# Residual rows of the second layer kept in DRAM instead of turned back by matmuls

### What is the reference?

```python
x = x + layernorm(attn(layernorm(x), Wq, Wk_down, Wv_down, Wk_up, Wv_up, Wo))
x = x + layernorm(ffn(layernorm(x), W_base, b_base, W_router, A, B))
# ffn: x @ W_base.T + b_base + mixture of two of eight low-rank experts (rank 16)
# x: 4 x 2048 x 4096 float32
```

### What does the change do?

All eight tiles' rows are stored to `xk` after the first block. S1 of the second block waits for these stores and moves behind the evictions of tiles 4 to 7; S2 moves behind T1. In the end the rows come back by halves of a tile (128x2048, 512 KB) into a ring of three places, one load after every second output store; `pe_back` and its calls go, the last loop's products use four banks in place of two, and the staging places of the output go from seven to six.

```diff
-        self.xk_h = nc.dram_tensor("xk", [128, D], BF16, kind="Internal").ap()
+        self.xk_h = nc.dram_tensor("xk", [8, 128, D], BF16, kind="Internal").ap()
...
-        self.XK = at("XK", 4096, BF16, K + 65536)
+        self.XK = [at(f"XK{i}", 2048, BF16, off) for i, off in enumerate((K + 65536, K + 69632, W + 3 * 4096))]
...
-        k = n % 7
+        k = n % 6
...
+    def load_rows(self, e, j):
+
+        e.dma_start(out=self.XK[j % 3][:], in_=self.xk_h[j // 2][:, 2048 * (j % 2):2048 * (j % 2 + 1)]).then_inc(self.l_xkr[j % 3], 16)
...
         e.wait_ge(self.s_add, 32)
-        e.dma_start(out=self.xk_h[:], in_=self.AU[:, 4096 * 7:4096 * 8]).then_inc(self.l_xk, 16)
+        for t in range(8):
+            e.dma_start(out=self.xk_h[t], in_=self.AU[:, 4096 * t:4096 * (t + 1)]).then_inc(self.l_xk, 16)
...
-        e.wait_ge(self.l_xk, 16)
+        e.wait_ge(self.l_xk, 128)
         e.wait_ge(self.s_bn3, 8 + 16 * NG)
-        e.dma_start(out=self.XK[:], in_=self.xk_h[:]).then_inc(self.l_xkr, 16)
+        self.load_rows(e, 0)
+        self.load_rows(e, 1)
+        e.wait_ge(self.s_sw, 56 * NG)
+        self.load_rows(e, 2)
         for n in range(32):
             t, k = divmod(n, 4)
             e.wait_ge(self.s_sum, n + 1)
-            e.dma_start(...).then_inc(self.l_out[n % 7], 16)
+            e.dma_start(...).then_inc(self.l_out[n % 6], 16)
+            if n % 2 == 1 and n // 2 + 3 < 16:
+                self.load_rows(e, n // 2 + 3)
...
         for t in range(8):
-            b = 4 + t % 2
-            if t < 2:
+            b = 4 + t % 4
+            if t < 4:
                 e.wait_ge(self.s_save, 24 * NG - 4 + t + 1)
             else:
-                e.wait_ge(self.s_fu, 8 + t - 2 + 1)
+                e.wait_ge(self.s_fu, 8 + t - 4 + 1)
             for u in range(8):
...
-                if u in (1, 2) and t >= 2:
-                    self.pe_back(e, t - 2, u + 1)
-                if t == 7 and u >= 4:
-                    self.pe_back(e, 6, u - 4)
-                elif t >= 1 and u in (4, 6):
-                    self.pe_back(e, t - 1, u // 2 - 2)
...
     def dve_sum(self, e, t, k):
         n, off = 4 * t + k, 4096 * t + 1024 * k
+        j = n // 2
+        if n >= 6:
+            e.wait_ge(self.l_out[n % 6], 16 * (n // 6))
+        if k % 2 == 0:
+            e.wait_ge(self.l_xkr[j % 3], 16 * (j // 3 + 1))
...
-        e.tensor_tensor(out=self.stage(n), in0=self.FU[:, off:off + 1024], in1=self.PP[BACK[n % 3]][:], op=ALU.add).then_inc(self.s_sum, 1)
+        rows = self.XK[j % 3][:, 1024 * (k % 2):1024 * (k % 2 + 1)]
+        e.tensor_tensor(out=self.stage(n), in0=self.FU[:, off:off + 1024], in1=rows, op=ALU.add).then_inc(self.s_sum, 1)
...
-        self.dve_s(e, 1, "S1")
-        self.dve_s(e, 1, "S2")
         for t in range(4, 8):
             self.dve_lora(e, t, 0, TD[t])
+        e.wait_ge(self.l_xk, 128)
+        self.dve_s(e, 1, "S1")
         self.dve_t(e, NG, "T1")
-        e.wait_ge(self.l_xk, 16)
+        self.dve_s(e, 1, "S2")
```

More of the change, by code:

```diff
@@ L61 @@
 UPB = (0, 1, 6, 7)
-BACK = (0, 1, 3)
 def x_item(n):
@@ L217, in __init__ @@
         self.STG = at("STG", 4096, F32, M)
-        self.OUT = at("OUT", 4096, F32, W)
+        self.OUT = at("OUT", 3072, F32, W)
         self.XQR = at("XQR", 4096, F32, W + 8 * 4096)
@@ L242, in __init__ @@
         self.l_own = [sem(f"l_own{i}") for i in range(8)]
-        self.l_out = [sem(f"l_out{i}") for i in range(7)]
+        self.l_out = [sem(f"l_out{i}") for i in range(6)]
         self.l_at = [sem(f"l_at{i}") for i in range(3)]
         self.l_sp = [sem(f"l_sp{i}") for i in range(4)]
-        self.l_first, self.l_xk, self.l_xkr = [sem(f"l_first{i}") for i in range(2)], sem("l_xk"), sem("l_xkr")
+        self.l_first, self.l_xk, self.l_xkr = [sem(f"l_first{i}") for i in range(2)], sem("l_xk"), [sem(f"l_xkr{i}") for i in range(3)]
         self.l_copy = sem("l_copy")
@@ L278, in __init__ @@
         self.s_agg3, self.s_std3, self.s_sc3, self.s_ya, self.s_yv = sem("s_agg3"), sem("s_std3"), sem("s_sc3"), sem("s_ya"), sem("s_yv")
-        self.s_back, self.s_sum = sem("s_back"), sem("s_sum")
+        self.s_sum = sem("s_sum")
     def bk(self, b, off=0, n=512, rows=128):
@@ L661, in sync @@
             e.wait_ge(self.s_sum, n + 1)
-            e.dma_start(out=self.out_h[128 * t:128 * (t + 1), 1024 * k:1024 * (k + 1)], in_=self.stage(n)).then_inc(self.l_out[n % 7], 16)
-        for n in range(25, 32):
-            e.wait_ge(self.l_out[n % 7], 16 * (n // 7 + 1))
+            e.dma_start(out=self.out_h[128 * t:128 * (t + 1), 1024 * k:1024 * (k + 1)], in_=self.stage(n)).then_inc(self.l_out[n % 6], 16)
+            if n % 2 == 1 and n // 2 + 3 < 16:
+                self.load_rows(e, n // 2 + 3)
+        for n in range(26, 32):
+            e.wait_ge(self.l_out[n % 6], 16 * (n // 6 + 1))
     def pe_spread(self, e, s):
@@ L1068, in pe_lora @@
                  start=False, stop=True).then_inc(self.s_lora, 1)
[L1070 to L1082, removed]
     def pe_layer(self, e):
@@ L1941, in dve_sum @@
         n, off = 4 * t + k, 4096 * t + 1024 * k
[L1942 to L1954, removed]
-        e.tensor_tensor(out=self.stage(n), in0=self.FU[:, off:off + 1024], in1=self.PP[BACK[n % 3]][:], op=ALU.add).then_inc(self.s_sum, 1)
+        j = n // 2
[3 more added lines that the diff above has]
+            e.wait_ge(self.l_xkr[j % 3], 16 * (j // 3 + 1))
+        if t < 7:
+            e.wait_ge(self.s_ya, 2 * t + k // 2 + 1)
+        elif k == 0:
+            e.wait_ge(self.s_yv, 1)
+        else:
+            e.wait_ge(self.s_ya, 14 + k)
+        rows = self.XK[j % 3][:, 1024 * (k % 2):1024 * (k % 2 + 1)]
+        e.tensor_tensor(out=self.stage(n), in0=self.FU[:, off:off + 1024], in1=rows, op=ALU.add).then_inc(self.s_sum, 1)
     def dve_layer(self, e):
@@ L1988, in dve_layer @@
                     self.dve_sum(e, t - 1, u // 2 - 2)
-            self.dve_lora(e, t, 7, 4 + t % 2)
+            self.dve_lora(e, t, 7, 4 + t % 4)
             e.wait_ge(self.s_bn3, 8 + 16 * NG + t + 1)
```

### What does the profiler show before the change?

The page is one execution under the profiler, slowest core; times in us unless marked ns, Lnnn a source line. Parts: engine busy times, 40 slices in busy tenths (PEclk is TensorE's granted clock), DMA queues, the critical chain, the costliest instruction groups (busy, mean ns, idle before and its releaser), DMA issues.

```text
span 1807.5 us, 39040 instructions; the slowest of 8 cores (1792.0 to 1807.5 us)
## 1 busy us (share of the span) xinstructions
PE 1723.0 (95%) x13512; PEld 1147.9 (64%) x13512; DVE 994.6 (55%) x1993; ACT 724.3 (40%) x1147; POOL 137.1 (8%) x265
## 2 busy tenths in 40 slices
PE   5999999998999999999589999999999999999997
PEld 2444555555555555555355888888665688888854
DVE  0499865554555554554226444434583766565567
ACT  2454456665666666665451111111375000100134
POOL 2101010000000000000000000001010110110100
PEclk9999999999999999999799999999999999999999
DMA  9995564544443454433834555557998556555866
GB/s 150 169 150 82 176 110 79 98 73 92 73 95 71 97 95 74 95 63 69 176 104 94 110 104 105 102 109 165 270 279 163 100 102 116 109 109 103 174 232 257
DMA packets 126893, 225.58 MB, mean 125 GB/s; under 512 B 43760, under 2 KB 80752, under 8 KB 124912
## 3 DMA queue, kind: packets, MB, share of 16 engines
q0 software_dynamic: 37008, 125.91, 42.0%
q1 hardware_dynamic: 53856, 88.77, 15.0%
q10 hardware_dynamic: 35840, 8.40, 2.7%
HBM read 295.95 MB, written 44.06 MB: 188 GB/s over the span
## 4 chain that ended last, share of the span: by engine, by line
PE 86%; DMA 9%; ACTq 1%; issue 1%; ACT 1%; DVE 0%; POOL 0%; DVEq 0%; SPq 0%; POOLq 0%
PE ps L991 32%; PE ps L787 17%; PE ps L920 11%; PE ps L866 6%; PE ps L843 6%; PE ps L703 5%; DMA XO<-xt 3%; DMA AT<-ats 2%; DMA ATS<-ON 2%; DMA ats<-ATS 2%; PE ps L744 2%; ACTq L1215 1%; PE ps L1052 1%; ACT PRB L1242 1%; PE ps L811 1%
## 5 line engine op out<-in xcount | busy, mean ns | idle before, releaser
L1242 ACT ACTIVATE PRB<-ps,ST 128x512 bf16<-128x512 f32 (+2 forms) x640 | 407.1, 643 | 259.4 <-PE ps L843 233.5
L991 PE MATMUL ps<-RING,SX 128*128 128x256 bf16 x3072 | 341.9, 273 | 0.0
L991 PEld LDWEIGHTS ps<-RING,SX 128*128 128x128 bf16 x3072 | 300.1, 98 | 35.3
L866 PEld LDWEIGHTS ps<-KV,PRB 128*128 128x128 bf16 x2304 | 185.5, 99 | 154.5 <-issue 9.4
L787 PE MATMUL ps<-XO,RING 128*128 128x512 bf16 x960 | 264.9, 380 | 0.1
L843 PE MATMUL ps<-QT,KV 128*128 128x512 bf16 (+3 forms) x768 | 232.8, 330 | 20.3 <-ACT PRB L1242 19.9
L866 PE MATMUL ps<-KV,PRB 128*128 128x129 bf16 x2304 | 239.7, 223 | 0.9 <-DVE ON L1638 0.4
L787 PE MATMUL ps<-TQ,RING 128*128 128x512 bf16 x720 | 202.7, 386 | 0.0
L1621 DVE TENSOR_TENSOR PRB<-PRB,MSK 128x128 bf16<-128x128 bf16 x256 | 56.4, 223 | 169.8 <-ACT PRB L1242 168.9
L1759 DVE TENSOR_TENSOR RING<-RING 128x2048 bf16<-128x2048 bf16 x96 | 110.9, 1218 | 66.6 <-PE ps L991 66.6
L991 PE MATMUL ps<-RING,X3T 128*128 128x256 bf16 x1152 | 132.1, 273 | 0.0
(11 more groups left out here) (210 smaller groups left out, 1842.6 us busy)
## 6 DMA issues: line engine op xcount, KB each, us to landing
RING<-wq POOLq DMA_DIRECT2D x64, 512.0 KB, 5.9
RING<-wo POOLq DMA_DIRECT2D x64, 512.0 KB, 8.2
RING<-wb POOLq DMA_DIRECT2D x64, 512.0 KB, 8.6
u<-SPL SPq DMA_DIRECT2D x40, 256.0 KB, 6.7
out<-OUT SPq DMA_DIRECT2D x17, 512.0 KB, 4.1
XT<-xt POOLq DMA_DIRECT2D x16, 512.0 KB, 24.7
XQR<-xq SPq DMA_DIRECT2D x16, 512.0 KB, 12.7
STG<-xq SPq DMA_DIRECT2D x16, 512.0 KB, 12.5
```

The lines of the kernel that those rows point to most:

```text
L866: ins = e.matmul(out=self.bk(b, PVO[blk], 129), lhsT=self.PRB[:, pb + off + 128 * k:pb + off + 128 * k + 128], rhs=self.KV[g % 2][:, vt:vt ...
L991: ins = e.matmul(out=self.bk(b, 0, 256), lhsT=lhs, rhs=self.RING[:, col:col + 256], start=(what in ("M2", "M1", "P5") and j == 0), stop=(j ...
L1242: e.activation(out=self.PRB[:, pb:pb + tot], in_=self.bk(J % 2, 0, tot), func=AF.Exp, bias=self.st(24 + h % 3), scale=ISQ).then_inc(self.s ...
```

### How long did it take before?

| what | value |
|---|---|
| time, median of 3 | 1816.73 us (1811.71 to 1827.42) |
| the profiled execution | 1809.08 us, span of its slowest core 1807.5 us |
| busy PE / DVE / ACT | 1723.0 (95%) / 994.6 (55%) / 724.3 us (40%) |
| chain that ended last | PE 86%, DMA 9% |
| HBM | read 295.95 MB, written 44.06 MB |
| mean `dve_sum`, rows from PSUM (L1955) | 1211 ns (into OUT, 16 of them) |
| mean `dve_sum`, rows from SBUF (L1950) | 1220 ns (into STG, 3 of them) |

### What did the forecast say?

It took VectorE's and ScalarE's chain to set the last pass's pace even without the turning, with the DMA engines just over full. The sum was 1816.7 - 1 + 4 + 3 + 2.6, about 1825 us, range 1811 to 1844.

### Did it help?

The kernel now needs 1.3% more time.

The kernel after takes 1839.34 us (median of 10 runs) against 1814.66 us before (10 runs): ratio 1.0133, 95% interval [1.0091, 1.0174], so about 24 us slower. The ratio leaves out one much longer execution of each kernel (2124.22 and 1979.87 us), which ran in a slower state of the chip. The profiled execution took 1836.42 us, with a span of 1834.9 us on its slowest core (core 4 again).

A forecast was written before the change was run, and what follows sets the result against it.

The forecast's parts named there:

- Removing the turning gains 0 to 2 us: Final dense pass, second layer: 224 matmuls go, about 13 us of TensorE's time, yet only 0 to 2 us are gained.
- one late eviction: Final dense pass: VectorE starts evicting a tile 0.90 us after its closing product starts, taken as VectorE already coming late.
- The rows overfill the DMA engines in the last pass, 4 us: Last pass: traffic of 366 GB/s, just over full, builds a backlog of 2 to 6 us at the end; 4 taken.
- the capacity: DMA engines in the last pass: a share of 0.68 at 240 GB/s, so full is about 353 GB/s.
- The larger store costs 3 us on average: Before S1 overwrites the rows: 8.39 MB instead of 1.05 must land, around 1410 to 1425; about 3 us of harm.
- S1 and S2 behind the evictions: First column group: VectorE is delayed by 9 us, S3 ends near 1458, and the P7 sweep waits about 2.6 us.
- The clear slowdown: Store lands near 1440, sharing full engines with weight loads; S1 and P5 stall 12 us: about 1845 us; over 1% slower 0.28.

### Why was the prediction right in direction and short in size?

The prediction said 1825 us in a range of 1811 to 1844, most likely within 1%, with 0.28 for slower by over 1%; the kernel took 1839.34 us, 1.33% more than before. **The main cause is DMA traffic in two places where the DMA engines had little room: on the slowest core, storing all eight tiles' rows at once lengthened the first dense pass of the second layer (columns 0 to 511) by 11.9 us, and bringing them back beside the output stores lengthened the last pass (columns 3584 to 4095) by 9.0 us.** A further 4.8 us is the new order on VectorE. With only one tile stored, the old order, and row loads an eighth as large, the kernel took 0.999 of the time before (interval 0.9958 to 1.0021): these three are all of the loss. The prediction had named all three places, but its terms came to some 9 us where the medians differ by 24.7; that the range held the time is due to its width and not to the sum.

- *Removing the turning gains 0 to 2 us, since VectorE's chain sets the last pass.* Right in size. With an eighth of the turning matmuls left in the kernel before, the last pass went from 63.5 to 63.0 us; without any, and with hardly any bytes for rows, to 62.6. Without the turning TensorE took 7.12 us a tile instead of 8.91, some 12.5 us over seven tiles, and that bought next to nothing: its last product started 24.8 us ahead of VectorE's last statistics, against 3.3 before. The reason given was half of it. The prediction read one late eviction (0.90 us behind its closing product) as a sign that VectorE was behind already; but VectorE's step was 8.59 us beside TensorE's 8.91, and its lag shrank from 1.86 us at the second tile to 0.55 at the seventh. The two were nearly even, so taking work off one of them could not gain more than the small difference.
- *The rows overfill the DMA engines in the last pass, 4 us.* The mechanism was right; the term was less than half of what came: 9.0 us, or 9.9 against the 62.6 us of the pass with hardly any bytes for rows. The step that failed is the capacity: full was worked out in proportion, 240 GB/s at a share of 0.68 giving 353. Measured at a share of 1.01 to 1.03 it was 295 to 303 GB/s while TensorE was at work. The 3.15 MB that a tile needs then take an estimated 10.4 to 10.7 us, and VectorE's step, once rows came late, became 10.76 us. The share counts the time of packets, and a packet of the same size took longer: an estimated 0.20 us against 0.16, from the number of packets and the share of the engines' time that they took. An output store landed in about 4 us before, in 9.1 to 10.7 after. The Trainium skill's page "HBM Reference" (Specifications (TRN2)) gives a core about 358 GB/s as its share of the memory that two cores use together; by it 3.15 MB would take an estimated 8.8 us, and this trace stayed below that rate (295 to 325 GB/s from 1760 to 1820 us).
- *The larger store costs 3 us on average.* This is the term that was furthest off: 2.3 to 11.9 us by core, 7.3 on average, 11.9 on the slowest, and the slowest counts. The prediction asked when the store lands and whether S1, the first sum that VectorE writes over the stored rows, waits for it. All eight stores had landed by about 1407 us, and S1 started directly behind the evictions, at 1438.03 us. Weight loads entered the prediction only as something that would delay the store. What came was the reverse: weight loads landed in 28.6 us instead of 7.8, TensorE waited 8.4 us for them and 1.0 for a bias, and after the waits it ran at a mean granted clock of 0.91, 16 matmuls taking 5.18 us instead of 3.61. With one tile stored these waits were gone and the stage was back at 71.8 us. The Trainium skill's page "DMA: Bandwidth & Descriptors" (Queues, rings and completion order) says that a DMA engine takes turns packet by packet among the queues with work; by that rule a long burst in one queue slows the short loads of another, and the landing times agree.
- *S1 and S2 behind the evictions make the sweep P7 of the first column group wait 2.6 us.* Right in place (the wait was 2.95 us), short in cost: 4.8 us on the stage of the six groups. The first 16 products after the wait took 3.34 us instead of 1.91; the wait and this loss make 4.4 us. With the old order the groups took 317.5 to 319.0 us again.
- *The clear slowdown was priced as a late store that stalls S1 and the sweep P5, 1845 us.* That stall did not come; a similar total came from weights and rows.

Single repairs are clear in their stage and not in the whole time. With one tile stored the kernel took 1.0103 of the time before, with the old order 1.0117, with row loads an eighth as large 1.0074, against 1.0133 for the change as it was, and the intervals overlap, the last one barely. With one tile stored and with the old order the last pass was up to 4 us longer than in the profile of the change as it was, and the second layer of the slowest core began 2 to 8 us later. Whether the last pass pays back what is saved ahead of it, or that chip was slower in it, was not settled.

### What carries over to other kernels?

Before trading matmuls for memory traffic, compare the pace of the engine that evicts behind them with TensorE's own: if the two are nearly even, the matmuls are worth almost nothing. Do not scale a DMA share linearly to 1; take the rate from a stretch that is full with the same kind of traffic. Here that gave 295 to 325 GB/s in the last pass, not 353, and full stretches with weight loads moved 196 to 273. And price a burst by what else wants the DMA engines while it drains, on the slowest core, not by when the burst itself is needed.

### What did the hardware show that was not expected?

TensorE lost more to short waits than the waits themselves: on the slowest core 9.4 us of waits for weights and a bias in the first dense pass went with 11.9 us of delay, at a mean granted clock of 0.91 from 1380 to 1400 us. And the cost of the same store differed widely between cores, 2.3 us on core 7 and 11.9 on core 4 (74.1 and 83.7 us against 71.8), though all of them run the same program on equal amounts of data. It went with the start: of the neighbours 0 and 1, 2 and 3, 4 and 5, 6 and 7, the one whose second layer began later, counted from its own first instruction, lost more: 10.2 to 11.9 us against 2.3 to 5.6 in the profile of the change as it was. This order held in all four profiles in which the eight tiles were stored. What links the two is not shown.
